# Waiting for half a score bank, and splitting the left-over value sums of an attention step in two

## The chip, the core and the metric

The kernel runs on one core of a Trainium2 chip. The metric is the device time of one execution in microseconds (us). An engine's name is short for its queue as well: PE is TensorE (matrix products, into PSUM), ACT is ScalarE (exponentials, copies), DVE is VectorE (reductions, elementwise work), POOL is GpSimd, SP issues most transfers.

## What is computed

One transformer block on 4 batches of 1024 tokens with 256 features: a modulated layer norm, attention with 16 heads of 64, then a routed feed-forward part with 16 experts. The change lies in the attention. Its softmax runs over the queries (the axis of the rows), not over the keys, and the mask leaves a query the keys at or before it:

```python
qkv = normed @ W_qkv.T + b_qkv
q, k, v = (qkv[..., 0], qkv[..., 1], qkv[..., 2])
scores = jnp.einsum('bqhd,bkhd->bhqk', q, k)
scores = jnp.where(causal_mask, -jnp.inf, scores)
attn = jax.nn.softmax(scores, axis=-2)
z = jnp.einsum('bhqk,bkhd->bqhd', attn, v)
...
x = x + ga * (z @ W_o.T + b_o)
```

## The kernel before

**Steps.** The heads are taken in pairs, 8 pairs per batch, 32 in all. One step of the main loop (`run_steps`, with the table of segments `SEGS`) works on one pair: it scores pair g, adds up what was left of the value sums of pair g-1, and projects queries, keys and values of pair g+1. Steps 1 to 8 hold only that and the turning of one row tile for the next batch; they are called plain steps here. Steps 9 to 30 (22 of them) also carry a finished tile of tokens through the output projection (`project_tile`, L952) and the router; they are called tile steps. Step 0 has no left-over sums, and step 31 has an order of visits of its own (`LAST_VISITS`), in which the left-over sums stay where they were.

**Blocks and visits.** The 1024 keys of a head make 8 blocks of 128. Block kb is scored against queries kb*128 to 1023, so that it has 1024 - 128*kb columns. The two heads of the pair use two PSUM tensors, `SC[0]` and `SC[1]`, of 1024 columns, which are two banks of 512 columns each. There is no room for all blocks at once, so they come in five visits: (0), (1), (2, 6), (4, 5), (3, 7). Two blocks of a visit share the tensor: block 2 lies in columns 256 to 1023 and 6 in 0 to 255; block 4 in 0 to 511, which is the first bank, and 5 in 640 to 1023, which is the second; block 3 in 384 to 1023 and 7 in 0 to 127.

**The chain of a visit.** PE writes the scores of both heads (`score`, L913); DVE finds each key's extreme and masks (`reduce`, L1630, one instruction per head and block, which ends with a read of its accumulator); ACT takes the exponential with its sum (`exponentials`, L1250, again one per head and block with a read of the accumulator); then PE may write the next visit's scores into the same banks. `score` begins with a wait until both heads have passed the last exponential of the visit before.

**Value sums.** The exponentials E times the scaled values vs give Z, a PSUM tensor of two banks (`weigh`, L925). The sums of blocks 0 and 1 (`EARLY`) run in the same step, after the fourth visit. Those of blocks 2 to 7 (`LATE`) run in the next step, all between visit (0) and visit (1). After them ACT copies Z out (`zs`, L1326), which frees Z for the projection of the queries (`project`, L883, pieces q0 and q1). In a plain step q0 and q1 stand between visit (1) and visit (2, 6) on PE; in a tile step `project_tile` stands there, and q0 and q1 come behind visit (2, 6).

**What sets the order.** Each engine's program is written out by hand and runs in that order; counting semaphores join the engines. No scheduler changes the order.

Of the kernel before, what the change touches and what calls it, by code (L numbers as in the profile page):

```python
# [15 lines left out]
P = 128  # L16
B, S, D = 4, 1024, 256
H, DH = 16, 64
# [8 lines left out]
HALF = 512  # L27
# [107 lines left out]

VISITS = [(0,), (1,), (2, 6), (4, 5), (3, 7)]
COLUMN = [0, P, 2 * P, 3 * P, 0, 5 * P, 0, 0]
SHARED = {6: 2, 7: 3}  # L140

# [14 lines left out]
def visits_of(st):  # L156

    return VISITS if st.has("proj") else LAST_VISITS


def order_of(st):

    return [kb for visit in visits_of(st) for kb in visit]


def column_of(st, kb):

    return (COLUMN if st.has("proj") else LAST_COLUMN)[kb]
# [7 lines left out]
def spare(st, kb):  # L176

    return not st.has("proj") and kb in SPARE


def done_with(st, kb):

    return order_of(st).index(kb) + 1


def through_visit(st, kb):

    return done_with(st, next(visit for visit in visits_of(st) if kb in visit)[-1])


def before_visit(st, visit):

    n = visits_of(st).index(visit)
    same = [v for v in visits_of(st)[:n] if spare(st, v[0]) == spare(st, visit[0])]
    return done_with(st, same[-1][-1]) if same else 0


def opens(st):
# [119 lines left out]
def adaln_block(nc, x_d, wqk_d, wv_d, bv_d, wo_d, bo_d, wg_d, bg_d, w1_d, b1_d, w2_d, b2_d, c_d, wmod_d, out_d):  # L318
    keep = ExitStack()
    with keep:  # L320
# [5 lines left out]
        def sb(name, shape, dt=F32, stack=keep):  # L326
            place[name] = top[0]
            size = 4
            for n in shape[1:]:
                size *= n  # L330
            top[0] += -(-size // 32) * 32
            return stack.enter_context(nc.sbuf_tensor(name, shape, dt))
# [51 lines left out]
        XQ = sb("XQ", [P, 2, 2, S], F32R, stack=att)  # L384
        XK = sb("XK", [P, 2, 2, S], F32R, stack=att)
# [128 lines left out]
        def score_bank(st, h, kb):  # L514
            return (XA, XB)[h] if spare(st, kb) else SC[h]
# [17 lines left out]
        scores_done = [sem(f"scores_done{h}") for h in range(2)]  # L533
        negmax_done = [sem(f"negmax_done{h}") for h in range(2)]
        exp_done = [sem(f"exp_done{h}") for h in range(2)]
# [273 lines left out]
        def _(pe):  # L809
# [20 lines left out]
            for half in range(2):  # L830
                pe.wait_ge(wide_hn, half + 1)
                for c in range(NC):
                    for t in range(TPB // 2):
                        last = pe.transpose(SC[half][:, c * HALF + t * P:c * HALF + (t + 1) * P],
                                            hw[:, half * TPB // 2 + t, c * P:(c + 1) * P], ident[:, :])
# [32 lines left out]
            def step(st):  # L868
                g, pp, ap = st.g, st.pp, st.att_par
# [30 lines left out]

                def score(visit):

                    for h in range(2):
                        pe.wait_ge(exp_done[h], st.of("expd", before_visit(st, visit)))
                    for kb in visit:
                        lo = kb * P
                        spans = [(lo, HALF), (HALF, S)] if lo < HALF else [(lo, S)]
                        for n, (a, z) in enumerate(spans):
                            at = column_of(st, kb) + a - lo
                            for t, (kp, qp) in enumerate(((0, 0), (0, 1), (1, 0))):  # L910
                                for h in range(2):
                                    rows = slice(DH * h, DH * h + DH)
                                    last = pe.matmul(score_bank(st, h, kb)[:, at:at + z - a], XK[rows, ap, kp, lo:lo + P],  # L913
                                                     XQ[rows, ap, qp, a:z], start=(t == 0), stop=(t == 2))
                                    if n == len(spans) - 1 and t == 2:
                                        last.then_inc(scores_done[h], 1)

                def weigh(blocks, done):

                    for kb in blocks:  # L920
                        lo = kb * P
                        spans = [(lo, HALF), (HALF, S)] if lo < HALF else [(lo, S)]
                        for a, z in spans:
                            for h in range(2):
                                last = pe.matmul(Z[DH * h:DH * h + DH, a:z], vs[:, kb, DH * h:DH * h + DH],  # L925
                                                 E[:, h, EOFF[kb] + a - lo:EOFF[kb] + z - lo], start=(kb == 0),
                                                 stop=(kb == (3 if z == HALF else TPB - 1)))
                    if done is not None:
                        last.then_inc(done, 1)
# [25 lines left out]
                att, proj, turn, post, late = (st.has(part) for part in ("att", "proj", "turn", "post", "late"))  # L955
# [69 lines left out]

                score(VISITS[0])
                if late:
                    pe.wait_ge(s["vscaled"], st.n("vscaled") - 1)
                    weigh(LATE[0:2], None)
                    pe.wait_ge(s["vscaled"], st.n("vscaled"))  # L1030
                    weigh(LATE[2:], s["pv"])

                score(VISITS[1])
                pe.wait_ge(s["low"], st.n("low"))
                pe.wait_ge(s["logged"], st.n("logged"))
                if post:
# [18 lines left out]

                score(VISITS[2])
                if post:
# [19 lines left out]

                score(VISITS[3])
                pe.wait_ge(s["vscaled"], st.of("vscaled", 1))
# [5 lines left out]

                score(VISITS[4])
                if proj:
# [130 lines left out]
        def _(act):  # L1218
# [4 lines left out]
            for half in range(2):  # L1223
                act.wait_ge(wide_h, half + 1)
                for t in range(half * TPB // 2, (half + 1) * TPB // 2):
                    last = act.activation(xw[:, t, :], hw[:, t, :], ACT.Square, accum_out=wss[:, t:t + 1])
# [6 lines left out]
            def exp_lot(lot):  # L1233

                n = LOTS[lot][1] - LOTS[lot][0]
                act.wait_ge(lot_shifted, lot + 1)
                act.activation(rb[:, 0:n, :], ra[:, 0:n, :], ACT.Exp).then_inc(lot_exp, 1)

            def step(st):
                pp, ap = st.pp, st.att_par  # L1240

                def exponentials(kb):

                    lo = kb * P
                    at = column_of(st, kb)
                    for h in range(2):
                        if h == 0:
                            act.wait_ge(s["pv"], st.of("pv", st.has("late") if kb in LATE else 0))
                        act.wait_ge(negmax_done[h], st.of("negmax", done_with(st, kb)))
                        act.activation(E[:, h, EOFF[kb]:EOFF[kb + 1]], score_bank(st, h, kb)[:, at:at + S - lo], ACT.Exp,  # L1250
                                       bias=nm[:, h, kb:kb + 1], scale=-1.0,
                                       accum_out=rs[:, kb, h:h + 1]).then_inc(exp_done[h], 1)
# [31 lines left out]
                att, proj, ln, turn, post, late = (st.has(part) for part in ("att", "proj", "ln", "turn", "post", "late"))  # L1284
# [35 lines left out]
                    return  # L1320

                exponentials(0)
                if late:
                    act.wait_ge(s["pv"], st.of("pv", 1))
                    act.wait_ge(z_out, 16 * (st.g - 1))
                    act.activation(zs[:, :], Z[:, :], ACT.Copy).then_inc(s["zevac"], 1)  # L1326
                    act.wait_ge(s["zevac"], st.of("zevac", 1))
                    act.dma_start(z_s[st.g - 1], zs[:, :]).then_inc(z_out, 16)
                exponentials(1)
                if post:  # L1330
                    turned()
                if turn:
# [13 lines left out]
                    take("k0")  # L1346
                if at_step(st, PICK):
                    exp_lot(0)
                exponentials(4)
                exponentials(5)  # L1350
                if proj and post:
                    take("k0")
                exponentials(3)
# [78 lines left out]
        def _(dve):  # L1432
# [51 lines left out]
            for half in range(2):  # L1484
                dve.wait_ge(wide_rr, half + 1)
                for t in range(half * TPB // 2, (half + 1) * TPB // 2):
                    last = dve.tensor_scalar(hw[:, t, :], hw[:, t, :], wrr[:, t:t + 1], None, ALU.mult)
# [87 lines left out]
            def step(st):  # L1575
                pp, ap = st.pp, st.att_par
# [40 lines left out]
                def reduce(visit):  # L1617

                    for kb in visit:
                        lo = kb * P  # L1620
                        at = column_of(st, kb)
                        for h in range(2):
                            dve.wait_ge(scores_done[h], st.of("scores", through_visit(st, kb)))
                            settle(dve, dve_passed)
                            if shared_with(st, kb) is not None:

                                dve.wait_ge(exp_done[h], st.of("expd", done_with(st, shared_with(st, kb))))
                                settle(dve, dve_passed)

                            dve.tensor_tensor_reduce(score_bank(st, h, kb)[:, at:at + S - lo], score_bank(st, h, kb)[:, at:at + S - lo], mask[:, 0:S - lo],  # L1630
                                                     1.0, BIG, ALU.add, ALU.min, nm[:, h, kb:kb + 1]).then_inc(negmax_done[h], 1)
# [79 lines left out]
                att, proj, ln, turn, post, late = (st.has(part) for part in ("att", "proj", "ln", "turn", "post", "late"))  # L1711
# [561 lines left out]
```

## Time and profile before

| | us |
|---|---|
| three runs | 1246.91, 1247.42 (median), 1248.38 |
| the profiled execution | 1248.56 |
| its span in the trace | 1246.7 |
| PE busy in the span | 1147.6 (92%) |
| DVE, ACT, POOL busy | 878.7 (70%), 693.7 (56%), 413.2 (33%) |
| PE idle at score products (L913), behind ACT's exponentials | 43.4 in 61 places |

The page is one execution. Times of rows count from the start of the span. A row of the timeline has start and duration, then engine, line, operation, output and inputs; in brackets behind it stands how long the engine had been idle and for whom it waited. The ends of PE's matmuls are modelled, so a row's end can reach a little over the next row's start; where PE follows PE, the difference of two starts is the better measure. Steps 1 to 8 lie between about 70 and 300 us, steps 9 to 30 between about 300 and 945 us; routing and the experts follow.

### The profile page before, as it was taken

How to read it: one execution, taken by the hardware profiler on the slowest of the kernel's cores; microseconds unless marked ns; L12 is line 12 of the kernel's file. 1: busy time of each engine (PE TensorE's matmuls, PEld its weight loads, DVE VectorE, ACT ScalarE, POOL GpSimd, SP SyncE). 2: the span in 40 equal slices, each digit the busy share in tenths (PEclk: the TensorE clock that was granted, in tenths of full speed). 3: DMA queues.
4: the chain of work that ended last, by engine and by line, in shares of the span. 5: the costliest groups of instructions: out<-in, count | busy, mean ns of one | idle time of the engine just before them, and what ended most of it. 6: DMA issues, size and time to landing. Idle time of an engine off the chain costs nothing.

```text
span 1246.7 us, 24150 instructions
## 1 busy us (share of the span) xinstructions
PE 1147.6 (92%) x7780; PEld 853.4 (68%) x7780; DVE 878.7 (70%) x2033; ACT 693.7 (56%) x1532; POOL 413.2 (33%) x566
## 2 busy tenths in 40 slices
PE   5788888888999999999999999999998966999995
PEld 2566555556666666767666666666666666999995
DVE  6667776756777777777777666767667564877874
ACT  2455555546556555555555555555555125878772
POOL 4221221212332323333333312323334543445453
PEclk8999999999999999999999999999999977999998
DMA  4522202102122212122223222133434585688751
GB/s 156 201 74 73 110 25 110 55 27 64 64 72 72 72 63 73 64 73 64 72 72 91 70 68 82 60 103 121 152 127 159 202 275 198 227 289 272 253 180 30
DMA packets 101790, 143.90 MB, mean 115 GB/s; under 512 B 10432, under 2 KB 72006, under 8 KB 101576
## 3 DMA queue, kind: packets, MB, share of 16 engines
q1 hardware_dynamic: 91608, 113.56, 28.1%
q10 hardware_dynamic: 4464, 16.25, 3.2%
q0 software_dynamic: 5632, 13.01, 2.9%
q8 instruction: 45, 0.74, 0.2%
q14 instruction: 41, 0.34, 0.1%
HBM read 98.69 MB, written 48.00 MB: 118 GB/s over the span
## 4 chain that ended last, share of the span: by engine, by line
PE 70%; ACT 11%; issue 9%; DVE 5%; DMA 2%; POOL 1%; DVEq 0%; SPq 0%; ACTq 0%; POOLq 0%
PE SC L913 19%; PE Z L925 12%; ACT E L1250 10%; PE SC L1172 7%; PE XA L952 7%; PE Z L1207 6%; PE Z L883 5%; PE XB L895 3%; PE XA L883 2%; PE XA L895 2%; PE XB L883 2%; PE SC L865 1%; PE XB L934 1%; DVE nm L1630 1%; PE XB L940 1%
## 5 line engine op out<-in xcount | busy, mean ns | idle before, releaser
L1250 ACT ACTIVATE E<-SC,nm 128x1024 f32<-128x1024 f32 (+2 forms) x506 | 372.1, 742 | 359.1 <-DVE nm L1630 358.9
L1630 DVE CUSTOM_DVE_ANT_0 SC<-SC,mask 128x1024 f32<-128x1024 f32 (+2 forms) x506 | 376.9, 783 | 176.6 <-PE SC L913 147.2
L913 PE MATMUL SC<-XQ,XK 64*128 64x512 f32 (+2 forms) x2286 | 252.0, 356 | 44.2 <-ACT E L1250 43.4
L913 PEld LDWEIGHTS SC<-XQ,XK 64*128 64x128 f32 x2286 | 193.3, 186 | 121.2 <-ACT E L1250 66.4
L925 PE MATMUL Z<-E,vs 128*64 128x512 f32 (+3 forms) x1536 | 263.1, 492 | 0.5 <-DVE vs L1603 0.5
L925 PEld LDWEIGHTS Z<-E,vs 128*64 128x64 f32 x1536 | 102.8, 137 | 143.5 <-issue 128.5
L1250 ACT ACTIVATION_READ_ACCUMULATOR E<-SC,nm 128x1 f32 x506 | 100.2, 198 | 0.0
L952 PE MATMUL XA<-woT,zt 128*128 128x256 f32 x384 | 87.0, 380 | 0.0
L2100 POOL TENSOR_TENSOR prs<-pve,mhalf 128x1 f32<-128x1 f32 x24 | 13.6, 567 | 193.4 <-DVE pve L1589 193.4
L952 PEld LDWEIGHTS XA<-woT,zt 128*128 128x128 f32 x384 | 71.1, 190 | 8.8 <-issue 0.2
L2227 POOL DMA_INDIRECT out<-yb,tok x32 | 48.6, 1519 | 84.6 <-DVE yb L1975 72.9
L1398 ACT ACTIVATE hh<-SC,b1t 128x256 f32<-128x256 f32 x128 | 53.2, 468 | 37.7 <-PE SC L1172 37.7
L1172 PE MATMUL SC<-bTh,W1h 128*128 128x256 f32 x256 | 73.6, 287 | 0.2 <-DVE bTl L1919 0.2
L1172 PE MATMUL SC<-bTl,W1h 128*128 128x256 f32 x256 | 73.5, 287 | 0.0
L1172 PE MATMUL SC<-bTh,W1l 128*128 128x256 f32 x256 | 73.4, 287 | 0.0
L1630 DVE DVE_READ_ACCUMULATOR2_ANT nm<- 128x1 f32 x512 | 72.3, 141 | 0.0
L1207 PE MATMUL Z<-modBr,hhl 128*128 128x256 f32 x248 | 69.9, 282 | 0.0
L1603 DVE TENSOR_TENSOR vs<-V,ri 128x256 f32<-128x256 f32 (+1 forms) x96 | 63.4, 661 | 7.0 <-DVE ri L1600 0.5
L1640 DVE SCALAR_TENSOR_TENSOR XQ<-Z,qkb,XQ 128x512 fp32r<-128x512 f32 x62 | 45.4, 746 | 15.5 <-ACT XQ L1262 15.5
L883 PE MATMUL Z<-hTh,Wh 128*128 128x512 f32 x124 | 52.8, 426 | 3.2 <-DVE hTl L1675 3.2
L1172 PEld LDWEIGHTS SC<-bTh,W1h 128*128 128x128 f32 x256 | 50.0, 196 | 0.6 <-issue 0.6
L1172 PEld LDWEIGHTS SC<-bTl,W1h 128*128 128x128 f32 x256 | 50.1, 196 | 0.0
(297 smaller groups left out, 2354.4 us busy)
## 6 DMA issues: line engine op xcount, KB each, us to landing
W<-in_w SPq DMA_DIRECT2D x32, 1024.0 KB, 8.6
z_s<-zs ACTq DMA_DIRECT2D x31, 512.0 KB, 2.6
zt<-z_s SPq DMA_DIRECT2D x24, 512.0 KB, 3.9
W<-in_wqk SPq DMA_DIRECT2D x33, 257.0 KB, 3.6
slots_s<-zt SPq DMA_DIRECT2D x16, 520.0 KB, 4.0
xb<-slots_s SPq DMA_DIRECT2D x16, 520.0 KB, 3.8
Wv<-in_wv SPq DMA_DIRECT2D x17, 256.0 KB, 2.9
xln<-in_x SPq DMA_DIRECT2D x24, 128.0 KB, 3.1
```

What stands on the lines that cost most here:

```text
L883: last = pe.matmul(bank, w[:, pp, c * QK + col:c * QK + col + P], x[:, st.b % 2, c, half * HALF:(half + 1) * HALF], start=(c == 0 and n == ...
L895: last = pe.matmul(bank[:, t * CV:(t + 1) * CV], x[:, st.b % 2, c, tok:tok + P], w[:, c * CV:(c + 1) * CV], start=(c == 0 and n == 0), sto ...
L913: last = pe.matmul(score_bank(st, h, kb)[:, at:at + z - a], XK[rows, ap, kp, lo:lo + P], XQ[rows, ap, qp, a:z], start=(t == 0), stop=(t == 2))
L925: last = pe.matmul(Z[DH * h:DH * h + DH, a:z], vs[:, kb, DH * h:DH * h + DH], E[:, h, EOFF[kb] + a - lo:EOFF[kb] + z - lo], start=(kb == 0 ...
L952: last = pe.matmul(XA[:, 0:D], zt[:, pp, c, :], woT[:, c, :], start=(c == 0), stop=(c == PAIRS - 1))
L1172: last = pe.matmul(hid[m][:, half * CAP:(half + 1) * CAP], w[:, k % 2, c, col:col + P], x[:, k % 2, c, :], start=(c == 0 and n == 0), stop ...
L1207: last = pe.matmul(bank, x, w, start=(m == 0 and n == 0), stop=(m == NM - 1 and n == 2))
L1250: act.activation(E[:, h, EOFF[kb]:EOFF[kb + 1]], score_bank(st, h, kb)[:, at:at + S - lo], ACT.Exp, bias=nm[:, h, kb:kb + 1], scale=-1.0, ...
L1398: last = act.activation(hh[:, k % 2, 2 * m + half, :], hid[m][:, half * CAP:(half + 1) * CAP], ACT.Relu, bias=b1t[:, k, 2 * m + half:2 * m ...
L1603: dve.tensor_tensor(vs[:, k0:k1, :].rearrange("p k (h d) -> p k h d", h=2), V[:, k0:k1, ap, :].rearrange("p k (h d) -> p k h d", h=2), ri[ ...
L1630: dve.tensor_tensor_reduce(score_bank(st, h, kb)[:, at:at + S - lo], score_bank(st, h, kb)[:, at:at + S - lo], mask[:, 0:S - lo], 1.0, BIG ...
L2227: pool.indirect_dma_start(out_rows, bass.IndirectOffsetOnAxis(tok[:, k, i, 0:1], 0), yb[:, k % 2, i, :], None, bounds_check=NT * P - 1, oo ...
```

## The change

The left-over sums are split in two: those of blocks 2 and 3 stay behind visit (0), those of blocks 4 to 7 now follow visit (1). ACT's copy of Z goes behind the exponentials of block 1. Each visit now writes its second bank first and waits for each bank by itself (`emptied`): for the exponentials of those blocks of the visit before that lie in this bank. The first visit of a step waits in its second bank only for block 3 of the step before, and in its first bank for block 7. The visit (4, 5) becomes (5, 4), so that block 5, alone in the second bank, is scored, reduced and passed to ACT ahead of block 4; DVE's wait (`scored_with`) is for those blocks only that share a bank with the one it reduces. No instruction of arithmetic is added or taken away.

```diff
--- before.py
+++ after.py
@@ -135,7 +135,7 @@
 
 
 
-VISITS = [(0,), (1,), (2, 6), (4, 5), (3, 7)]
+VISITS = [(0,), (1,), (2, 6), (5, 4), (3, 7)]
 COLUMN = [0, P, 2 * P, 3 * P, 0, 5 * P, 0, 0]
 SHARED = {6: 2, 7: 3}
 
@@ -183,16 +183,35 @@
     return order_of(st).index(kb) + 1
 
 
-def through_visit(st, kb):
-
-    return done_with(st, next(visit for visit in visits_of(st) if kb in visit)[-1])
-
-
-def before_visit(st, visit):
+def spans_of(kb):
+
+    lo = kb * P
+    return [(HALF, S), (lo, HALF)] if lo < HALF else [(lo, S)]
+
+
+def half_of(st, kb, a):
+
+    return 0 if spare(st, kb) else (column_of(st, kb) + a - kb * P) // HALF
+
+
+def halves_of(st, kb):
+
+    return {half_of(st, kb, a) for a, _ in spans_of(kb)}
+
+
+def scored_with(st, kb):
+
+    visit = next(visit for visit in visits_of(st) if kb in visit)
+    return max(done_with(st, x) for x in visit if halves_of(st, x) & halves_of(st, kb))
+
+
+def emptied(st, visit, half):
 
     n = visits_of(st).index(visit)
     same = [v for v in visits_of(st)[:n] if spare(st, v[0]) == spare(st, visit[0])]
-    return done_with(st, same[-1][-1]) if same else 0
+    if same:
+        return max(done_with(st, x) for x in same[-1] if half in halves_of(st, x))
+    return -1 if half == 1 and st.has("late") else 0
 
 
 def opens(st):
@@ -900,20 +919,23 @@
 
                 def score(visit):
 
-                    for h in range(2):
-                        pe.wait_ge(exp_done[h], st.of("expd", before_visit(st, visit)))
-                    for kb in visit:
+                    pieces = [(kb, a, z) for half in (1, 0) for kb in visit for a, z in spans_of(kb) if half_of(st, kb, a) == half]
+                    waited = None
+                    for kb, a, z in pieces:
+                        half = half_of(st, kb, a)
+                        if half != waited:
+                            for h in range(2):
+                                pe.wait_ge(exp_done[h], st.of("expd", emptied(st, visit, half)))
+                            waited = half
                         lo = kb * P
-                        spans = [(lo, HALF), (HALF, S)] if lo < HALF else [(lo, S)]
-                        for n, (a, z) in enumerate(spans):
-                            at = column_of(st, kb) + a - lo
-                            for t, (kp, qp) in enumerate(((0, 0), (0, 1), (1, 0))):
-                                for h in range(2):
-                                    rows = slice(DH * h, DH * h + DH)
-                                    last = pe.matmul(score_bank(st, h, kb)[:, at:at + z - a], XK[rows, ap, kp, lo:lo + P],
-                                                     XQ[rows, ap, qp, a:z], start=(t == 0), stop=(t == 2))
-                                    if n == len(spans) - 1 and t == 2:
-                                        last.then_inc(scores_done[h], 1)
+                        at = column_of(st, kb) + a - lo
+                        for t, (kp, qp) in enumerate(((0, 0), (0, 1), (1, 0))):
+                            for h in range(2):
+                                rows = slice(DH * h, DH * h + DH)
+                                last = pe.matmul(score_bank(st, h, kb)[:, at:at + z - a], XK[rows, ap, kp, lo:lo + P],
+                                                 XQ[rows, ap, qp, a:z], start=(t == 0), stop=(t == 2))
+                                if (a, z) == spans_of(kb)[-1] and t == 2:
+                                    last.then_inc(scores_done[h], 1)
 
                 def weigh(blocks, done):
 
@@ -1027,10 +1049,11 @@
                 if late:
                     pe.wait_ge(s["vscaled"], st.n("vscaled") - 1)
                     weigh(LATE[0:2], None)
+
+                score(VISITS[1])
+                if late:
                     pe.wait_ge(s["vscaled"], st.n("vscaled"))
                     weigh(LATE[2:], s["pv"])
-
-                score(VISITS[1])
                 pe.wait_ge(s["low"], st.n("low"))
                 pe.wait_ge(s["logged"], st.n("logged"))
                 if post:
@@ -1320,13 +1343,13 @@
                     return
 
                 exponentials(0)
+                exponentials(1)
                 if late:
                     act.wait_ge(s["pv"], st.of("pv", 1))
                     act.wait_ge(z_out, 16 * (st.g - 1))
                     act.activation(zs[:, :], Z[:, :], ACT.Copy).then_inc(s["zevac"], 1)
                     act.wait_ge(s["zevac"], st.of("zevac", 1))
                     act.dma_start(z_s[st.g - 1], zs[:, :]).then_inc(z_out, 16)
-                exponentials(1)
                 if post:
                     turned()
                 if turn:
@@ -1346,8 +1369,8 @@
                     take("k0")
                 if at_step(st, PICK):
                     exp_lot(0)
+                exponentials(5)
                 exponentials(4)
-                exponentials(5)
                 if proj and post:
                     take("k0")
                 exponentials(3)
@@ -1620,7 +1643,7 @@
                         lo = kb * P
                         at = column_of(st, kb)
                         for h in range(2):
-                            dve.wait_ge(scores_done[h], st.of("scores", through_visit(st, kb)))
+                            dve.wait_ge(scores_done[h], st.of("scores", scored_with(st, kb)))
                             settle(dve, dve_passed)
                             if shared_with(st, kb) is not None:
 
```

**PE, a tile step, from the left-over sums on.** In both pieces the rows with vs are value sums: the first four are blocks 2 and 3, and the four that begin with 64x512 behind a register row are blocks 4 to 7. The rows with XQ and XK are visit (1). Before:

```order
L925 MATMUL Z<-E,vs 64x256 x2
L925 MATMUL Z<-E,vs 64x512 x2
L925 MATMUL Z<-E,vs 64x128 x2
L925 MATMUL Z<-E,vs 64x512 x2
L1030 REGISTER_ALU
L925 MATMUL Z<-E,vs 64x512 x2
L925 MATMUL Z<-E,vs 64x384 x2
L925 MATMUL Z<-E,vs 64x256 x2
L925 MATMUL Z<-E,vs 64x128 x2
L904 REGISTER_ALU
L913 MATMUL SC<-XQ,XK 128x384 x6
L913 MATMUL SC<-XQ,XK 128x512 x6
```

Now, in the same place:

```order
L947 MATMUL Z<-E,vs 64x256 x2
L947 MATMUL Z<-E,vs 64x512 x2
L947 MATMUL Z<-E,vs 64x128 x2
L947 MATMUL Z<-E,vs 64x512 x2
L928 REGISTER_ALU
L935 MATMUL SC<-XQ,XK 128x512 x6
L935 MATMUL SC<-XQ,XK 128x384 x6
L1055 REGISTER_ALU
L947 MATMUL Z<-E,vs 64x512 x2
L947 MATMUL Z<-E,vs 64x384 x2
L947 MATMUL Z<-E,vs 64x256 x2
L947 MATMUL Z<-E,vs 64x128 x2
```

Visit (1) moved ahead of the sums of blocks 4 to 7, and its second bank (512 columns) comes first.

**ACT, a plain step, from the exponentials of block 0 (1024 columns) on.** Before:

```order
L1250 ACTIVATE E,rs<-SC,nm 128x1024 x2
L1324 REGISTER_ALU
L1325 REGISTER_ALU
L1326 ACTIVATE zs<-Z 128x1024
L1328 ISA
L1328 DMA z_s<-zs 128x1024
L1249 REGISTER_ALU
L1250 ACTIVATE E,rs<-SC,nm 128x896 x2
```

Now:

```order
L1273 ACTIVATE E,rs<-SC,nm 128x1024 x2
L1272 REGISTER_ALU
L1273 ACTIVATE E,rs<-SC,nm 128x896 x2
L1348 REGISTER_ALU
L1349 REGISTER_ALU
L1350 ACTIVATE zs<-Z 128x1024
L1352 ISA
L1352 DMA z_s<-zs 128x1024
```

The copy of Z and its transfer moved behind the two exponentials of block 1 (896 columns).

**PE, the fourth visit of a step, with the waits.** Before, block 4 (512 columns) and then block 5 (384):

```order
L904 REGISTER_ALU
L913 MATMUL SC<-XQ,XK 128x512 [waits exp_done1,exp_done0]
L913 MATMUL SC<-XQ,XK 128x512 x5
L913 MATMUL SC<-XQ,XK 128x384 x6
L1079 REGISTER_ALU
```

Now:

```order
L928 REGISTER_ALU
L935 MATMUL SC<-XQ,XK 128x384 [waits exp_done1,exp_done0]
L935 MATMUL SC<-XQ,XK 128x384 x5
L928 REGISTER_ALU
L935 MATMUL SC<-XQ,XK 128x512 [waits exp_done1,exp_done0]
L935 MATMUL SC<-XQ,XK 128x512 x5
```

Block 5 comes first, and there are two waits, one for each bank, where there was one.

## Rows read from the trace of the kernel before

**Rows 1.** Busy time by stretch: window, length, then PE, PEld, DVE, ACT, POOL.

```profile
120.00:300.00 180.00, 156.44 (x1058) 105.83 (x1060) 122.94 (x319) 102.43 (x249) 35.83 (x56) 0.99 0.18 64
300.00:600.00 300.00, 296.47 (x1972) 205.17 (x1970) 222.37 (x581) 171.67 (x416) 98.80 (x143) 1.00 0.22 72
```

**Rows 2.** PE's waits, first from 60 to 300, then 300 to 960: total, times, longest.

```profile
PE SC L913 <- ACT E L1250: 27.3, 33, 1.6
...
PE SC L913 <- ACT E L1250: 9.1, 25, 1.0
```

**Rows 3.** Timeline of PE in a tile step: visits (L913) and value sums (L925).

```profile
592.98 1.65 PE L913 MATMUL SC<-XQ,XK 64*128 64x512 f32 x12
594.56 4.74 PE L925 MATMUL Z<-E,vs 128*64 128x256 f32 x32
599.23 1.50 PE L913 MATMUL SC<-XQ,XK 64*128 64x384 f32 x12
...
612.59 3.44 PE L925 MATMUL Z<-E,vs 128*64 128x512 f32 x16
616.32 1.58 PE L913 MATMUL SC<-XQ,XK 64*128 64x128 f32 x18 [0.30 <-ACT E L1250]
```

**Rows 4.** The same step's timeline: ACT's last reads of blocks 0 and 5, DVE between.

```profile
598.35 0.19 ACT L1250 ACTIVATION_READ_ACCUMULATOR E<-SC,nm 128x1 f32 x1
...
612.82 0.70 DVE L1630 CUSTOM_DVE_ANT_0 SC<-SC,mask 128x512 f32<-128x512 f32 x1 [0.43 <-PE SC L913]
...
615.97 0.21 ACT L1250 ACTIVATION_READ_ACCUMULATOR E<-SC,nm 128x1 f32 x1
```

**Rows 5.** Timeline of PE in the last steps: sums of blocks 2 and 3 alone.

```profile
970.95 2.59 PE L925 MATMUL Z<-E,vs 128*64 128x256 f32 x16 [0.46 <-DVE vs L1603]
973.46 0.62 PE L934 MATMUL XB<-wg,h2T 128*128 128x16 f32 x4
```

**Rows 6.** Timeline of PE in a plain step, visit (0) to the visit (3, 7).

```profile
153.66 1.66 PE L913 MATMUL SC<-XQ,XK 64*128 64x512 f32 x12 [0.95 <-ACT E L1250]
155.24 4.74 PE L925 MATMUL Z<-E,vs 128*64 128x256 f32 x32
159.91 1.49 PE L913 MATMUL SC<-XQ,XK 64*128 64x384 f32 x12
...
161.53 0.48 PE L883 MATMUL Z<-hTh,Wh 128*128 128x512 f32 x1
...
165.08 1.67 PE L913 MATMUL SC<-XQ,XK 64*128 64x256 f32 x18 [0.51 <-ACT E L1250]
...
171.30 1.50 PE L913 MATMUL SC<-XQ,XK 64*128 64x512 f32 x12 [1.56 <-ACT E L1250]
...
176.45 1.58 PE L913 MATMUL SC<-XQ,XK 64*128 64x128 f32 x18 [0.28 <-ACT E L1250]
```

**Rows 7.** The same step on DVE and ACT: block 0, the copy zs, blocks 1 and 2.

```profile
155.46 1.23 DVE L1630 CUSTOM_DVE_ANT_0 SC<-SC,mask 128x1024 f32<-128x1024 f32 x1 [0.32 <-PE SC L913]
...
158.98 0.19 ACT L1250 ACTIVATION_READ_ACCUMULATOR E<-SC,nm 128x1 f32 x1
160.11 1.03 ACT L1326 ACTIVATE zs<-Z 128x1024 f32<-128x1024 f32 x1 [0.94 <-PE Z L925]
...
164.74 0.19 ACT L1250 ACTIVATION_READ_ACCUMULATOR E<-SC,nm 128x1 f32 x1
...
169.69 0.19 ACT L1250 ACTIVATION_READ_ACCUMULATOR E<-SC,nm 128x1 f32 x1
```

**Rows 8.** Three waits of PE and its granted clock behind (windows: seventh number).

```profile
251.21 0.80 PE L883 MATMUL Z<-hTh,Wh 128*128 128x512 f32 x1 [3.17 <-DVE hTl L1675]
...
963.51 2.22 PE L913 MATMUL SC<-XQ,XK 64*128 64x128 f32 x18 [2.12 <-ACT E L1250]
...
171.30:172.70 1.40, 1.40 (x12) 1.12 (x12) 0.52 (x1) 0.43 (x1) 0.00 (x0) 1.00 0.00 0
963.50:965.70 2.20, 2.19 (x20) 1.87 (x20) 1.48 (x8) 1.50 (x6) 0.26 (x1) 0.69 1.03 421
```

## What the change was predicted to do

> **What bounds the kernel now.** I read the busy time by stretch first. From 300 to 600 us, in the tile steps, PE is busy for 296.5 of 300 us [rows 1]: a microsecond that is put into PE's queue there lengthens the run by a microsecond, and only 1% can be won. From 120 to 300 us, in the plain steps, PE is busy for 156.4 of 180 us [rows 1], so there is room. The list of PE's waits names it: 27.3 us in 33 waits for ACT's exponentials up to 300 us, and 9.1 us in 25 waits behind that [rows 2]. These 36 us are all that earlier score products can win. Then I read one step of each kind in the timeline, PE's rows and beside them the last exponential of each visit. In the tile step visit (0) starts at 592.98, the left-over sums at 594.56, visit (1) at 599.23 with no wait [rows 3]. The last read of block 0's exponentials ends at 598.35 + 0.19 = 598.54 [rows 4]. So the sums (4.67 us from start to start) cover the whole chain of block 0, with 0.5 us to spare. In the plain step PE waits four times: 0.95, 0.51, 1.56 and 0.28 us [rows 6].
>
> **Tile steps: the head.** The sums of blocks 2 and 3 alone run in the last step, from 970.95 to 973.46, 2.51 us [rows 5]; those of 4 to 7 are then 4.67 - 2.51 = 2.16. With only the first part behind visit (0), PE is through at 594.56 + 2.51 = 597.07. Visit (1) has to wait for both heads of block 0 in both banks, since block 0 fills both, so that waiting by bank helps nothing here. Its scores can start 0.15 us after ACT's last read: block 1's read ends at 164.74 + 0.19 = 164.93 [rows 7], and PE goes on at 165.08 [rows 6]. That makes 598.54 + 0.15 = 598.69. A new wait of 1.62 us arises. Visit (1) starts 0.54 earlier than before, but now 2.16 us of sums follow it, and everything behind (turning, tile projection, visit (2, 6)) comes 2.16 - 0.54 = 1.62 later. PE has no idle time later in the step to give this back. ACT's copy of Z, now behind block 1, delays nobody here: visit (1) and exponentials take 5.02 us (159.91 to 164.93) [rows 6, 7], and the queries' projection stands behind the tile projection and visit (2, 6).
>
> **Tile steps: the tail.** Visit (3, 7) waits 0.30 us [rows 3], 9.1 / 25 = 0.36 on the mean [rows 2]. Before, the last read of the fourth visit ends at 615.97 + 0.21 = 616.18 [rows 4], while the sums of blocks 0 and 1 end at 612.59 + 3.44 = 616.03 [rows 3]. DVE stood idle for 0.43 us until the whole visit was scored [rows 4]; with block 5 first it starts that much earlier, which is more than the wait. I take -0.36, the whole wait.
>
> **Plain steps.** I go once around, in the times of rows 6 and 7.
> - Visit (5, 4): block 5 need not wait for block 6, only for block 2, whose read ends at 169.69 + 0.19 = 169.88. It has 384 of the visit's 896 columns, 0.6 of 1.5 us, and gets done within the old wait of 1.56. Block 4 starts as before at 171.30. So the sums behind end 0.6 earlier, and the wait of 0.28 ahead of visit (3, 7) goes: -0.88.
> - Visit (0): its second bank, half of 1.58 us (153.66 to 155.24), moves into the old wait of 0.95: scores done 0.88 + 0.79 = 1.67 earlier. DVE cannot use all of it. It had only 0.32 idle before block 0, since it scales values until then; so block 0's exponentials end 0.88 + 0.32 = 1.20 earlier.
> - Visit (1): before, block 0's last read ended at 158.98 + 0.19 = 159.17, so scores were free to start at 159.32, and did at 159.91. Now 158.12, 1.79 earlier. The sums of 2 and 3 end at 155.24 - 1.67 + 2.51 = 156.08: a wait of 2.04.
> - From visit (1) to (2, 6): before 165.08 - 159.91 = 5.17. Here q0 goes into Z, which ACT must have copied out, and ACT does that now behind block 1: 5.02 after the visit's start, plus 1.03 for the copy and 0.15 for the release, 6.20. PE is there after 1.62 (161.53 - 159.91) and 2.16 of sums, 3.78, and waits 2.42. q0 and q1 take 165.08 - 0.51 - 161.53 = 3.04, so visit (2, 6) starts after 9.24: +4.07.
>
> The net is 4.07 - 1.79 = +2.28 for a plain step, seven times 16.0. Step 7 already waits 3.17 us in front of q1 [rows 8], which the later q0 now covers: 2.28 - 3.17 = -0.89.
>
> **Clock.** In this trace a wait of 1.56 us leaves the granted clock at 1.00, while after one of 2.12 it was 0.69 on the mean of the next 2.2 us, which mixes the two levels 2.4 and 1.2 GHz, and the visit there took 2.22 instead of 1.58 [rows 8, 6]. The new waits of 2.42 are on the far side of that; I charge 2.22 - 1.58 = 0.64 once in each of 8 plain steps, 5.1 us. The tile steps' 1.62 is next to 1.56, and I charge nothing. The Trainium skill (TensorE: Matmul & The Clock Gate, Part 1) says that idleness of PE halves its clock until it has worked for a while; the rows agree, and if it applied to every new wait, it would give rival 1.
>
> **Split waits.** Each step has about five more waits in the middle of a visit. No row shows such a wait when it is already fulfilled; PE's rows stand close across the fulfilled waits between pieces, so I take nothing, and as an estimate 0.05 us each at most, 31 * 5 * 0.05 = 8 us.
>
> **Sum.** Plain steps 16.0 - 0.9 = 15.1. Step 9 takes a plain tail into a tile head: 2.16 - 1.79 = +0.4. 21 tile heads at 1.62: 34.0. 22 tails at -0.36: -7.9. Clock 5.1. Total +46.7, from 1248.56 of the profiled execution 1295.3; that execution is 1.1 above the median of 1247.42, so 1294 beside the median. Bounds: a tile head between 1.4 and 1.9 (0.25 either way for the release and the two parts' split), a plain step between 0.8 and 3, clock between 0 and 10, split waits up to 8. The low ends give 29.4 + 0.4 - 7.9 + 3.6 = 25.5, the high ones 39.9 + 0.4 - 5.5 + 20 + 10 + 8 = 73: 1273 to 1320.
>
> **Rivals.**
> 1. The clock falls at the tile steps' waits too. For: 1.62 lies between 1.56, where it held, and 2.12, where it fell. Against: it is much nearer to the first. Price: 0.64 on the visit and about as much on the sums behind it, 21 * 1.3 = 27: 1321. Chance 0.12.
> 2. The copy of Z does not hold PE in the plain steps (its transfer and copy hide somewhere). Then visit (1) to (2, 6) takes PE's 1.62 + 2.16 + 3.04 = 6.82, 1.65 more than before against 1.79 won, and without the clock's 5.1 the total is 34.0 + 0.4 - 7.9 - 1 = 25.5: 1273. Against it stands the order of ACT, where the copy is behind block 1. Chance 0.10.
> 3. Faster: the old waits go, and the new one does not arise, since PE reaches visit (1) only once block 0 is through. Then 9 plain steps win 1.79 and 22 tails 0.36, 24 us: 1223. That needs sums of 4.13 us (594.56 to 598.69) behind visit (0), and 2.51 are there; it decides from there on. Chance 0.03.
> 4. The loss of the head is small and gain and loss cancel within 0.2%, which is about what a measurement of this kernel can tell from no change. Nothing names the place where PE would get 40 us back. Chance 0.03.
>
> **How the numbers follow.** The forecast, PE starved ahead of visit (1) in every step, has 0.72, and its time is 1294. Rivals 1 and 2 end on the same side, so slower has 0.94, same 0.03, faster 0.03. The range reaches from rival 2's time less 5 to the high bound and rival 1's time: 1268 to 1322; rivals 3 and 4 and the far ends of rival 1 are left out.
>
> **What would show it.** A wait of PE at the score products of about 1.6 us after 16 matmuls of value sums in every tile step; in plain steps a second one of about 2.4 us ahead of q0, put down to ACT's zs. No wait any more ahead of visit (3, 7), and block 5 started ahead of block 6's exponentials. Tile steps 1.3 us longer from one visit (0) to the next, plain ones 2 to 3. If visit (1) follows the sums of blocks 2 and 3 without a wait, the forecast is wrong at its base; if q0 shows no wait for zs, rival 2 holds; a granted clock under 1.00 behind the tile steps' waits is rival 1.

## The result, and the profile after

| | before | after |
|---|---|---|
| median of the runs, us | 1247.16 (1246.13 to 1248.38, 4 runs) | 1296.35 (1296.03 to 1296.70, 4 runs) |
| ratio to before | | 1.0394, 95% interval 1.0376 to 1.0412 |
| span of the profiled execution, us | 1246.7 | 1294.3 |

The change makes the kernel 49 us slower; 1294 was predicted. Two lines of the page after, PE's busy time (PEld: weight loads) and the score products:

```profile
PE 1163.9 (90%) x7780; PEld 850.2 (66%) x7780; DVE 879.6 (68%) x2033; ACT 694.6 (54%) x1532; POOL 413.1 (32%) x566
...
L935 PE MATMUL SC<-XQ,XK 64*128 64x512 f32 (+1 forms) x2286 | 258.4, 360 | 66.6 <-ACT E L1273 65.1
```

PE has as many matmuls as before, and its busy time fell from 92% to 90% of a longer span. PE stands idle for 1294.3 - 1163.9 = 130.4 us where it was 1246.7 - 1147.6 = 99.1: 31 of the 48 us are idle time. The other 16 are the same matmuls taking longer. Where the waits are, PE's list of waits after shows, from 60 to 305 us and then from 305 to 1000 us:

```profile
PE SC L935 <- ACT E L1273: 20.7, 22, 2.0
PE Z L902 <- ACT zs L1350: 12.1, 8, 1.9
...
PE SC L935 <- ACT E L1273: 37.4, 24, 2.7
```

In the tile steps 9.1 us of waits [rows 2] became 37.4, about one of 1.54 us in each step. In the plain steps 27.3 us [rows 2] became 20.7 at the score products, but 12.1 us ahead of the queries' projection are new, all put down to the copy of Z. The same in two stretches, from visit (1) of step 1 to that of step 9, and on to that of step 30. Columns as in rows 1; the seventh number is the granted clock. After:

```profile
73.36:322.14 248.78, 214.58 (x1361) 135.60 (x1362) 158.79 (x409) 134.06 (x320) 45.45 (x72) 0.97 0.18 63
322.14:968.52 646.38, 611.83 (x4025) 419.76 (x4025) 448.41 (x1162) 347.59 (x842) 198.14 (x297) 1.00 0.23 76
```

The same stretches before:

```profile
75.03:305.95 230.92, 201.73 (x1364) 135.50 (x1362) 159.47 (x408) 132.77 (x320) 45.60 (x73) 0.99 0.19 67
305.95:922.00 616.05, 608.30 (x4027) 422.84 (x4025) 446.67 (x1161) 347.99 (x842) 198.16 (x297) 1.00 0.24 79
```

The plain steps got 248.78 - 230.92 = 17.9 us longer, the tile steps 646.38 - 616.05 = 30.3. In the tile stretch PE stood idle for 616.05 - 608.30 = 7.8 us before, and for 34.6 after. In the plain stretch its idle time grew by 5.0 us only (29.2 to 34.2), and its busy time by 12.9 (201.73 to 214.58): there the granted clock is lower, 0.97 for 0.99, and some rows are longer, as shown below. A tile step of after, PE's timeline, to be held against rows 3:

```profile
615.96 3.44 PE L947 MATMUL Z<-E,vs 128*64 128x512 f32 x16
619.33 1.58 PE L935 MATMUL SC<-XQ,XK 64*128 64x512 f32 x18
...
626.82 2.59 PE L947 MATMUL Z<-E,vs 128*64 128x256 f32 x16
630.95 1.49 PE L935 MATMUL SC<-XQ,XK 64*128 64x512 f32 x12 [1.54 <-ACT E L1273]
632.36 2.38 PE L947 MATMUL Z<-E,vs 128*64 128x512 f32 x16
```

Behind the sums of blocks 2 and 3, PE waits 1.54 us for block 0; visit (1) starts 630.95 - 626.82 = 4.13 us behind the start of the sums. Visit (3, 7) follows the sums of blocks 0 and 1 without the 0.30 of rows 3. A plain step of after, for rows 6:

```profile
145.61 1.67 PE L935 MATMUL SC<-XQ,XK 64*128 64x512 f32 x18
150.56 0.80 PE L935 MATMUL SC<-XQ,XK 64*128 64x384 f32 x6 [0.30 <-ACT E L1273]
151.84 0.96 PE L935 MATMUL SC<-XQ,XK 64*128 64x512 f32 x6 [0.48 <-ACT E L1273]
156.10 1.58 PE L935 MATMUL SC<-XQ,XK 64*128 64x512 f32 x18
160.61 2.00 PE L935 MATMUL SC<-XQ,XK 64*128 64x512 f32 x12
162.54 2.59 PE L947 MATMUL Z<-E,vs 128*64 128x256 f32 x16
166.89 1.49 PE L935 MATMUL SC<-XQ,XK 64*128 64x512 f32 x12 [1.77 <-ACT E L1273]
168.31 2.38 PE L947 MATMUL Z<-E,vs 128*64 128x512 f32 x16
170.61 0.44 PE L962 MATMUL XB<-ident,hn 128*128 128x128 f32 x2
172.94 0.47 PE L902 MATMUL Z<-hTh,Wh 128*128 128x512 f32 x1 [1.89 <-ACT zs L1350]
175.90 1.68 PE L935 MATMUL SC<-XQ,XK 64*128 64x512 f32 x18
```

From the first row to the last it is one round. Visit (5, 4) comes in two pieces with 0.30 and 0.48 us of wait where there was one of 1.56 [rows 6]; (3, 7) and (0) start without a marked wait, but the row of (0), which now has a wait between its two banks, takes 2.00 us where it took 1.66 [rows 6]; then come the two new waits, 1.77 and 1.89.

### The profile page after: what moved, and what is told of

Its sections match the earlier page's. It is cut to its first block, busy times and chain, and to the rows that moved or that the text cites. A ratio compares the mean times of both kernels' runs of the same rounds, so it can differ in the third digit from the quotient of the medians.

```text
span 1294.3 us, 24373 instructions
## 1 busy us (share of the span) xinstructions
PE 1163.9 (90%) x7780; PEld 850.2 (66%) x7780; DVE 879.6 (68%) x2033; ACT 694.6 (54%) x1532; POOL 413.1 (32%) x566
## 4 chain that ended last, share of the span: by engine, by line
PE 72%; issue 10%; ACT 8%; DVE 6%; POOL 1%; DMA 1%; DVEq 1%; ACTq 0%; SPq 0%; POOLq 0%
PE SC L935 17%; PE Z L947 14%; ACT E L1273 8%; PE Z L902 7%; PE SC L1195 7%; PE Z L1230 7%; PE XA L974 6%; PE XA L902 3%; PE XB L902 2%; PE XA L914 2%; PE XB L914 2%; DVE SC L1653 1%; PE SC L884 1%; PE XB L956 1%; PE XB L962 1%
## 5 line engine op out<-in xcount | busy, mean ns | idle before, releaser
L935 PE MATMUL SC<-XQ,XK 64*128 64x512 f32 (+1 forms) x2286 | 258.4, 360 | 66.6 <-ACT E L1273 65.1
L935 PEld LDWEIGHTS SC<-XQ,XK 64*128 64x128 f32 x2286 | 189.9, 187 | 170.6 <-issue 153.8
L947 PE MATMUL Z<-E,vs 128*64 128x512 f32 (+3 forms) x1536 | 274.1, 500 | 0.5 <-DVE vs L1626 0.5
L1421 ACT ACTIVATE hh<-SC,b1t 128x256 f32<-128x256 f32 x128 | 53.1, 468 | 37.4 <-PE SC L1195 37.4
L902 PE MATMUL Z<-hTh,Wh 128*128 128x512 f32 x124 | 53.4, 431 | 12.1 <-ACT zs L1350 12.1
L2117 POOL TENSOR_TENSOR pt<-pt,modB 128x256 f32<-128x256 f32 x24 | 17.6, 735 | 103.9 <-DVE pt L1707 103.9
L902 PE MATMUL Z<-hTh,Wl 128*128 128x512 f32 x124 | 50.5, 407 | 0.0
```

What stands on the lines that cost most here:

```text
L902: last = pe.matmul(bank, w[:, pp, c * QK + col:c * QK + col + P], x[:, st.b % 2, c, half * HALF:(half + 1) * HALF], start=(c == 0 and n == ...
L1421: last = act.activation(hh[:, k % 2, 2 * m + half, :], hid[m][:, half * CAP:(half + 1) * CAP], ACT.Relu, bias=b1t[:, k, 2 * m + half:2 * m ...
```

## Experiments

Each was timed beside the kernel before. The table has the ratio with its 95% interval; the kernel before had a median of 1247.57 in the first four and of 1246.83 in the last three.

| run | median, us | ratio to before |
|---|---|---|
| e1_banks | 1225.10 | 0.982 (0.980 to 0.984) |
| e2_split | 1320.03 | 1.057 (1.054 to 1.059) |
| e3_copy_first | 1295.26 | 1.039 (1.037 to 1.041) |
| e4_sums_2to5 | 1273.32 | 1.020 (1.019 to 1.022) |
| e5_sums_2to4 | 1278.77 | 1.025 (1.024 to 1.027) |
| e6_whole_visit | 1237.12 | 0.992 (0.991 to 0.994) |
| e7_more_waits | 1246.84 | 1.000 (0.999 to 1.002) |

### e1_banks: only the waits by bank

```diff
                     weigh(LATE[0:2], None)
-
-                score(VISITS[1])
-                if late:
                     pe.wait_ge(s["vscaled"], st.n("vscaled"))
                     weigh(LATE[2:], s["pv"])
+
+                score(VISITS[1])
...
-                exponentials(1)
                 if late:
                     act.wait_ge(s["pv"], st.of("pv", 1))
...
                     act.dma_start(z_s[st.g - 1], zs[:, :]).then_inc(z_out, 16)
+                exponentials(1)
```

> The changed kernel with the left-over sums of blocks 2 to 7 all ahead of visit (1) again and the copy of Z ahead of block 1's exponentials again; waits by bank, the order of the banks and (5, 4) stay. My theory: the whole loss comes from the split sums, and the waits by bank are a gain by themselves: 22 tile tails at 0.33 us and 9 plain steps at 1.67 us, 1247 - 7 - 15 = 1225 us; no wait of PE ahead of visit (1), none ahead of (3, 7). Rival, that the loss comes from the waits by bank (more wait instructions in PE's queue, or DVE and ACT starved by another order): 1247 or above.

It took 1225.1 us, 1.8% less than before, as the theory had it. The waits by bank, with the order (5, 4), are a gain, and the whole loss is the split's. PE in a tile step and the busy time from 300 to 600 us:

```profile
603.81 1.69 PE L935 MATMUL SC<-XQ,XK 64*128 64x512 f32 x12
605.43 4.74 PE L947 MATMUL Z<-E,vs 128*64 128x256 f32 x32
610.10 1.50 PE L935 MATMUL SC<-XQ,XK 64*128 64x512 f32 x12
...
632.73 1.69 PE L935 MATMUL SC<-XQ,XK 64*128 64x512 f32 x12
...
300.00:600.00 300.00, 299.53 (x1986) 206.89 (x1985) 223.97 (x593) 176.05 (x429) 97.57 (x143) 1.00 0.22 72
```

The step is 632.73 - 603.81 = 28.92 us long, 0.34 less than the 622.24 - 592.98 = 29.26 of before, and PE has half a microsecond of idle time in 300. A plain step at a granted clock of 1.00 takes 26.75 us (126.35 to 153.10 in its trace) for 28.28, so that it gains 1.53 of the 1.67 expected. This version beats both kernels.

### e2_split: only the split sums

```diff
                     weigh(LATE[0:2], None)
+
+                score(VISITS[1])
+                if late:
                     pe.wait_ge(s["vscaled"], st.n("vscaled"))
                     weigh(LATE[2:], s["pv"])
-
-                score(VISITS[1])
...
+                exponentials(1)
                 if late:
                     act.wait_ge(s["pv"], st.of("pv", 1))
...
-                exponentials(1)
```

> The kernel before with only the sums of blocks 4 to 7 moved behind visit (1) and the copy of Z behind block 1's exponentials; waits for whole visits and (4, 5) as before. My theory: worse than the whole change, since its gains are missing: 21 tile heads at 1.55, plain steps at +3.3 (0.6 earlier visit (1), 3.9 later q0), some 5 us of lower clock: 1247 + 33 + 25 + 5 = 1310 us; a wait of 1.5 us ahead of visit (1) in every tile step. Rival, that the split is harmless and the waits by bank lose: about 1247.

1320 us, 10 more than expected, and far from the rival's 1247. The plain steps show where a part of the 10 lies, four of them in a row by windows:

```profile
69.50:102.61 33.11, 26.99 (x170) 17.80 (x171) 20.19 (x52) 16.74 (x41) 6.63 (x10) 0.95 0.22 82
102.61:134.18 31.57, 25.40 (x171) 16.74 (x172) 19.96 (x52) 16.75 (x41) 4.75 (x8) 1.00 0.14 50
134.18:167.25 33.07, 26.97 (x170) 17.68 (x171) 20.12 (x52) 16.74 (x41) 6.64 (x10) 0.95 0.22 83
167.25:198.82 31.57, 25.41 (x170) 16.78 (x171) 19.96 (x52) 16.74 (x41) 4.75 (x8) 1.00 0.13 47
```

At a granted clock of 1.00 a plain step takes 31.57, which is 3.3 above the 28.28 of before (131.63 to 159.91 in its trace), as expected. Every second step is granted 0.95 and takes 1.5 us more, with waits that differ by less than 0.1 us (1.50 ahead of visit (1) in the first two, 1.79 and 1.88 ahead of q0). The tile steps took 1.7 us more than before and not 1.55 (359.43 to 390.42, 30.99 for 29.26), and three of them, behind waits of 2.63, 1.89 and 2.63 us, were granted 0.95 and took 33.0 to 34.2.

### e3_copy_first: the copy of Z ahead of block 1's exponentials

```diff
-                exponentials(1)
                 if late:
                     act.wait_ge(s["pv"], st.of("pv", 1))
...
                     act.dma_start(z_s[st.g - 1], zs[:, :]).then_inc(z_out, 16)
+                exponentials(1)
```

> The changed kernel with ACT's copy of Z ahead of block 1's exponentials again (the sums stay split). My theory: only the plain steps change. q0 then waits for the copy alone, 1.1 instead of 1.9 us, and block 1's exponentials, which now wait for the copy, end at 7.0 us behind visit (1)'s start, ahead of PE at 8.0: -0.8 in each of 8 steps, 1289 us with some clock. Tile steps stay at 30.6 us. Rival, that the copy's place costs nothing: 1296. Another: block 1 becomes the one that is late, and tile steps get longer.

A plain step on PE, from visit (1) on:

```profile
104.76 1.50 PE L935 MATMUL SC<-XQ,XK 64*128 64x512 f32 x12 [1.77 <-ACT E L1273]
106.18 2.37 PE L947 MATMUL Z<-E,vs 128*64 128x512 f32 x16
...
109.85 0.47 PE L902 MATMUL Z<-hTh,Wh 128*128 128x512 f32 x1 [0.93 <-ACT zs L1349]
...
112.81 1.67 PE L935 MATMUL SC<-XQ,XK 64*128 64x512 f32 x18
```

The mechanism is there: the wait ahead of q0 falls from 1.89 to 0.93, and visit (1) to (2, 6) takes 112.81 - 104.76 = 8.05 instead of 175.90 - 166.89 = 9.01. The time does not show it: 1295.26 (four runs from 1291.64 to 1297.38) against 1296.35, where 1289 was expected. The interval of the ratio overlaps that of the change, so whether the place of the copy gains anything is not settled by time. The four runs differ in their mean granted clock, from 0.974 in the fastest, which is the profiled one, to 0.965 and 0.966 in the two slowest. Step 7 pays 2.03 us ahead of q1 in the trace: the turned rows that q1 needs stand on ACT behind block 1's exponentials, which now come later.

### e4_sums_2to5 and e5_sums_2to4: the cut at other places

```diff
                     weigh(LATE[0:2], None)
+                    pe.wait_ge(s["vscaled"], st.n("vscaled"))
+                    weigh(LATE[2:4], None)
 
                 score(VISITS[1])
                 if late:
-                    pe.wait_ge(s["vscaled"], st.n("vscaled"))
-                    weigh(LATE[2:], s["pv"])
+                    weigh(LATE[4:], s["pv"])
```

e5 has 3 where e4 has 4.

> The changed kernel with the cut one place later: sums of blocks 2 to 5 behind visit (0), of 6 and 7 behind visit (1). My theory: 2304 of 2688 columns of 4.67 us are 4.0 us, and the chain of block 0 needs 4.1, so that the wait ahead of visit (1) falls from 1.54 to about 0.1 in tile steps: 22 * 1.45 = 32 us less than the changed kernel, 1264 us; plain steps keep their loss at q0. Rival, that the order (visit (1) ahead of any sums, copy behind block 1) and not the uncovered time costs: 1290 or more.

> The changed kernel with the cut between blocks 4 and 5: sums of 2 to 4 behind visit (0), of 5 to 7 behind visit (1). My theory, that what counts is the time that the sums cover of block 0's chain of 4.1 us: 1920 of 2688 columns are 3.3 us, so that the wait ahead of visit (1) in a tile step is about 0.7, between 1.54 with two blocks and none with four, and the tile steps take 29.8 us. In the plain steps the copy of Z behind block 1 sets the pace whatever the cut, with a longer wait ahead of q0 and a lower clock, as with the cut behind block 5: about 1282 us. Rival, that any visit (1) ahead of sums costs the same: 1296.

PE in a tile step, e5 (sums of blocks 2 to 4 ahead):

```profile
614.39 1.65 PE L935 MATMUL SC<-XQ,XK 64*128 64x512 f32 x12
615.97 3.44 PE L947 MATMUL Z<-E,vs 128*64 128x256 f32 x20
620.10 1.49 PE L935 MATMUL SC<-XQ,XK 64*128 64x512 f32 x12 [0.68 <-ACT E L1274]
...
644.16 1.65 PE L935 MATMUL SC<-XQ,XK 64*128 64x512 f32 x12
```

And e4 (blocks 2 to 5 ahead), with a plain step's wait ahead of q0 and a plain step's window:

```profile
620.39 1.65 PE L935 MATMUL SC<-XQ,XK 64*128 64x512 f32 x12
621.97 4.09 PE L947 MATMUL Z<-E,vs 128*64 128x256 f32 x24
626.10 1.49 PE L935 MATMUL SC<-XQ,XK 64*128 64x512 f32 x12
...
649.70 1.65 PE L935 MATMUL SC<-XQ,XK 64*128 64x512 f32 x12
...
110.96 0.77 PE L902 MATMUL Z<-hTh,Wh 128*128 128x512 f32 x1 [3.37 <-ACT zs L1351]
...
104.92:137.98 33.06, 28.30 (x170) 18.10 (x171) 19.95 (x52) 16.79 (x40) 6.65 (x10) 0.90 0.09 27
```

In all three cuts visit (1) starts 4.13 us behind the start of the sums (620.10 - 615.97, 626.10 - 621.97, and 4.13 in the change): block 0's chain sets it, and not the sums. The wait is 1.54, 0.68 and none with two, three and four blocks in front, and the step takes 30.61 (630.95 less the same row a step earlier, 600.34), 29.77 and 29.31. So in the tile steps it is the uncovered time that costs, not the new order as such; rival and theory are told apart. Of the times, e5 came out 3 us below the 1282 expected, e4 9 above its 1264. In e4 I had left the plain steps as they were in the change, but with less work behind visit (1) PE arrives at q0 earlier, waits 3.37 us there, and is granted 0.90 of its clock in the step, which lasts 33.06 instead of 30.21; the next is granted 0.95 and lasts 31.72. The eight plain steps take 332.70 - 73.27 = 259.4 us, 10.6 more than in the change, which covers the missing 9.

### e6_whole_visit: DVE's wait by bank without PE's

```diff
     if same:
-        return max(done_with(st, x) for x in same[-1] if half in halves_of(st, x))
-    return -1 if half == 1 and st.has("late") else 0
+        return max(done_with(st, x) for x in same[-1])
+    return 0
```

> The version of 1225 us (waits by bank and (5, 4), sums not split) with PE again waiting for all blocks of the visit before in either bank; the order (5, 4) and DVE's own wait by bank stay. My theory: block 5 still reaches DVE ahead of block 4, so that the wait ahead of (3, 7) stays gone in tile steps (22 * 0.33 = 7 us); in plain steps PE no longer starts block 5 ahead of block 6's exponentials, nor visit (0) ahead of block 7's, which are 1.4 of the 1.67 us won per step: 1247 - 7 - 3 = 1237 us. Rival, that all of the gain hangs on DVE's start, and PE's waits by bank are worth nothing: 1225.

The edit stands on top of e1's, which is not shown again. 1237.1 us, as expected: of the 22 us that e1 wins, about 10 belong to DVE's earlier start with the order (5, 4), 12 to PE's waits by bank. PE in a plain step:

```profile
151.88 1.63 PE L935 MATMUL SC<-XQ,XK 64*128 64x512 f32 x12 [0.95 <-ACT E L1272]
...
169.49 1.49 PE L935 MATMUL SC<-XQ,XK 64*128 64x384 f32 x12 [1.56 <-ACT E L1272]
...
174.28 1.59 PE L935 MATMUL SC<-XQ,XK 64*128 64x512 f32 x18
```

The waits ahead of visits (0) and (5, 4) are back at the 0.95 and 1.56 of rows 6, the one ahead of (3, 7) stays gone.

### e7_more_waits: fulfilled waits in the middle of a visit

```diff
                         for n, (a, z) in enumerate(spans):
+                            for h in range(2):
+                                pe.wait_ge(exp_done[h], st.of("expd", before_visit(st, visit)))
                             at = column_of(st, kb) + a - lo
```

> The kernel before with the wait of each score visit repeated, with the same counts, ahead of every further piece of a block, where it is always fulfilled; nothing else changes. It measures what fulfilled waits in the middle of a visit cost, which the prediction took as nothing with 0.05 us each as the most. My theory: 1247 us, within 0.2%. Rival, that each stops PE's weight loads for some 0.1 us: 1247 + 31 * 3 * 0.1 = 1256 us.

The waits stand ahead of every piece, 12 in a step, the first of each visit included. 1246.84 against 1246.83: such waits cost nothing that can be measured.

## Why the prediction was right, and where its terms were off

The likeliest case came about, 1296.35 against 1294, inside the range; the rivals that end faster or unchanged fell. The mechanism is the one predicted, but part of the closeness is luck: the tile steps came out 3.8 us above their terms and the plain steps 2.3 below. By its steps:

- **Tile head.** Visit (1) starts 4.13 us behind the start of the sums, which is the 598.69 - 594.56 of the prediction; e4 and e5 show that block 0's chain sets it. The wait is 1.54 for 1.62, as the row of the sums reaches to 2.59 where the prediction took 2.51 from start to start. That waiting by bank helps nothing at visit (1) held: with whole visits, in e2, the wait is 1.54 too. Mis-sized is the second part of the sums, taken as the difference 2.16; from start to start it is 2.31 (632.36 to 634.67 in the trace of after). So the head costs 1.75 and not 1.62: visit (1) starts 0.54 earlier behind visit (0), as predicted, and visit (2, 6) 2.29 later behind visit (1).
- **Tile tail.** The wait ahead of (3, 7) is gone. From the fourth visit to (3, 7) it was 616.32 - 611.17 = 5.15 us and is 619.33 - 614.53 = 4.80, so that 0.35 of the 0.36 came. e6 shows that DVE's earlier start, with the order (5, 4), removes it. Head and tail together were to cost 1.26 us a step. A steady step went from 622.24 - 592.98 = 29.26 to 30.61, 1.35. The row of before that ends its step:

```profile
622.24 1.65 PE L913 MATMUL SC<-XQ,XK 64*128 64x512 f32 x12
```

- **Tile steps in all.** Predicted 21 times 1.26, 26.5 us; measured 30.3. Beside the 0.09 in each step two waits of 2.67 and 2.65 and a low clock in step 9 were not foreseen. DVE and PE of after, the first of the two:

```profile
562.38 0.87 DVE L1626 TENSOR_TENSOR vs<-V,ri 128x256 f32<-128x256 f32 x1
...
564.39 1.58 DVE L1626 TENSOR_TENSOR vs<-V,ri 128x512 f32<-128x512 f32 x1
565.89 1.22 DVE L1653 CUSTOM_DVE_ANT_0 SC<-SC,mask 128x1024 f32<-128x1024 f32 x1
...
569.73 1.49 PE L935 MATMUL SC<-XQ,XK 64*128 64x512 f32 x12 [2.67 <-ACT E L1273]
```

  There DVE's two scalings of values for the step before ran 0.87 and 1.58 us, where they run 0.42 and 1.09 a step later (at 593.91 and 595.27), and block 0 had to wait for them. Why they ran longer is not shown. Before the change the larger one ran 1.57 us in the same step (at 535.41), and the sums hid this but for 0.48 us (the wait ahead of visit (1) at 540.74 in its trace). Now every delay of block 0 reaches PE in full.
- **Plain steps.** The round of after shown above has the four predicted events in their places. The sizes were off: the net was to be +2.28 and is 30.21 - 28.28 = +1.93 at full clock. The waits ahead of visit (1) and q0 are 1.77 and 1.89 for 2.04 and 2.42. PE comes to q0 4.16 behind visit (1)'s start (172.94 - 1.89 - 166.89) and not 3.78, since the sums of blocks 4 to 7 take 170.61 - 168.31 = 2.30 instead of 2.16 and the end of the turning adds the rest; this shortens the wait and not the step. What shortens the step is ACT's chain, which lets q0 start 172.94 - 166.89 = 6.05 behind visit (1) for 6.20 predicted: the copy starts at 171.78, 0.10 before the end of block 1's last read, where the prediction added them up. Visit (1) to (2, 6) took 9.01, 9.24 predicted. Step 7, which was to gain 0.25 with its share of the clock, gained 32.74 - 31.19 = 1.55: the wait of 3.17 ahead of q1 [rows 8] is gone, as predicted, and the granted clock of 0.95 that it has now it had before too. The ends of the plain steps in the bounds are 3.2 and 20.8 by the stated 0.8 and 3, and not 3.6 and 20, which shifts the range by less than 1 us.
- **Clock.** 5.1 us were charged, 0.64 in each plain step, behind the wait of 2.42. The sum was near, but the account was not right: five of the eight plain steps are granted 0.95 and lose 1 to 2 us, and three lose nothing. Two steps of after, visit (1) to visit (1), and two stretches behind waits of visit (1) in tile steps:

```profile
104.54:136.68 32.14, 27.35 (x172) 17.56 (x172) 19.95 (x52) 16.77 (x40) 6.63 (x10) 0.95 0.09 26
136.68:166.89 30.21, 25.82 (x170) 16.41 (x171) 19.83 (x52) 16.77 (x40) 4.74 (x8) 1.00 0.30 113
...
322.20:327.00 4.80, 4.80 (x24) 2.62 (x26) 2.50 (x6) 1.46 (x3) 0.58 (x2) 0.64 0.19 68
...
569.70:574.00 4.30, 4.27 (x33) 2.75 (x34) 2.58 (x6) 1.44 (x3) 0.57 (x1) 1.00 0.21 71
```

  Rival 1, a lower clock behind the tile steps' waits, came true in step 9 alone (0.64 behind a wait of 2.05); the steady 1.54 left it at 1.00.
- **Split waits.** Taken as nothing, and nothing by e7.
- **Rival 2**, that the copy of Z holds nobody in the plain steps, fell by the 12.1 us of waits put down to it; e3 shortened them by moving it, though its time does not show a gain.

## What to carry to other kernels

Ask of work that stands between a producer and the wait for its result how long the chain behind the producer is, and keep at least that much work there: here 4.13 us of chain had 4.67 us of sums in front, and taking the sums of four blocks away cost 30.61 - 28.92 = 1.69 us in every tile step beside e1, although no arithmetic was added. Two changes that come together are worth costing apart: the waits by bank with the order (5, 4) alone win 22 us, the split alone loses 72. And when the producer of a buffer moves back, look at who is waiting for the buffer: in the plain steps PE waited 12.1 us in all for the copy of Z. That placing the copy earlier pays was not shown, as e3's time is not told apart from that of the change.

## What the runs showed that was not expected

The length of one wait of PE does not tell whether its granted clock falls. After a wait of 2.67 us it stayed at 1.00 in the stretch shown above, after one of 2.05 it was 0.64; in e2 steps with nearly equal waits were granted 1.00 and 0.95 by turns, 31.57 and 33.1 us long. The clearest pair is the second of the two long waits of the tile steps: it is 2.65 us in the change and in e3, but in the change the 4.6 us behind it (from 846.01) were granted 1.00 and the step took 32.39 us, and in e3 (from 841.41) they were granted 0.67 and it took 34.07. In the low stretch of step 9 the granted clock is 0.50 (323.00 to 325.00 in the trace of after), which is the lower of two levels, 1.2 and 2.4 GHz. The Trainium skill (TensorE: Matmul & The Clock Gate, Part 1) describes a gate that watches PE's activity and has two levels; the 0.50 and the 1.00 here agree with that. Which waits are hit has to be read from each step.
